# Softmax row sums in a vision transformer block: read from the exponentials and inverted small, or spread and inverted large

**Trace summary.** One profiled execution on the slowest core, in us unless ns is written; L12 is line 12 of the kernel. 1 busy time (PEld: TensorE's weight loads), 2 busy tenths in 40 slices (PEclk: granted clock), 3 DMA queues, 4 the chain that ended last, 5 costly groups with the idle time before them and its releaser, 6 DMA issues.

```text
span 439.2 us, 7371 instructions; the slowest of 8 cores (427.6 to 439.2 us)
## 1 busy us (share of the span) xinstructions
PE 362.4 (83%) x2534; PEld 309.7 (71%) x2534; DVE 319.5 (73%) x986; ACT 189.0 (43%) x492; POOL 111.3 (25%) x138
## 2 busy tenths in 40 slices
PE   6678898785787789977997699797997987777797
PEld 4677786664666568856886588686786776677696
DVE  0468999799798957999599669976899945434231
ACT  1044567762436747623366376432465550023000
POOL 1110231210112327430013256400113653014420
PEclk9969898899795879999798699876998699899989
DMA  7991221000000018000000073000000810000810
GB/s 206 244 325 31 56 83 48 10 0 1 1 2 0 2 26 195 1 1 2 0 1 1 1 173 76 2 0 1 0 1 2 206 44 0 0 2 14 204 32 27
DMA packets 13749, 22.24 MB, mean 51 GB/s; under 512 B 2378, under 2 KB 10700, under 8 KB 13456
## 3 DMA queue, kind: packets, MB, share of 16 engines
q1 hardware_dynamic: 13712, 21.77, 18.7%
HBM read 10.93 MB, written 1.20 MB: 28 GB/s over the span
## 4 chain that ended last, share of the span: by engine, by line
PE 42%; DVE 42%; ACT 7%; issue 4%; DMA 2%; POOL 1%; SPq 1%; DVEq 0%; ACTq 0%; POOLq 0%
DVE bank L891 16%; PE bank L1110 11%; PE bank L1268 8%; DVE bank L909 6%; DVE neg_max L901 6%; PE bank L1119 4%; PE bank L1210 4%; PE bank L1175 4%; PE bank L1284 4%; PE bank L1163 2%; PE bank L1191 2%; ACT xn L636 2%; ACT probs L686 2%; DVE stats L826 2%; DVE k L871 1%
## 5 line engine op out<-in xcount | busy, mean ns | idle before, releaser
L891 DVE SCALAR_TENSOR_TENSOR bank<-masks,diff,bank 98x140 f32<-98x140 uint8 (+2 forms) x576 | 150.5, 337 | 10.3 <-PE bank L1163 10.3
L686 ACT ACTIVATE probs<-bank,neg_max 98x196 f32<-98x196 f32 x192 | 71.5, 429 | 74.2 <-DVE neg_max L901 73.9
L1110 PE MATMUL bank<-x2t,w_fc 128*128 128x392 f32 x280 | 69.6, 395 | 9.3 <-DVE xt L842 6.3
L1268 PE MATMUL bank<-w_out,hid 128*98 128x192 f32 x336 | 63.9, 343 | 11.1 <-DVE o L911 6.3
L1268 PEld LDWEIGHTS bank<-w_out,hid 128*98 128x98 f32 x336 | 56.4, 175 | 14.9 <-DVE o L911 7.0
L1110 PEld LDWEIGHTS bank<-x2t,w_fc 128*128 128x128 f32 x280 | 55.8, 216 | 12.3 <-DVE xt L842 6.9
L1175 PE MATMUL bank<-ident,probs 98*98 98x98 f32 x384 | 55.1, 270 | 7.3 <-ACT probs_t L696 7.1
L696 ACT COPY probs_t<-bank 98x392 f32<-98x392 f32 x96 | 47.2, 491 | 28.6 <-PE bank L1175 28.4
L901 DVE TENSOR_REDUCE neg_max<-bank 98x2 f32<-98x392 f32 x96 | 54.4, 566 | 3.3
L574 POOL TENSOR_TENSOR hid<-hid 128x392 f32<-128x392 f32 x42 | 35.1, 838 | 70.0 <-ACT hid L725 69.9
L1175 PEld LDWEIGHTS bank<-ident,probs 98*98 98x98 f32 x384 | 39.8, 137 | 18.2 <-ACT probs_t L696 7.6
(11 more groups left out here) (98 smaller groups left out, 388.7 us busy)
## 6 DMA issues: line engine op xcount, KB each, us to landing
late_gates<-comb_t SPq DMA_DIRECT2D x28, 196.0 KB, 3.3
x<-in_x SPq DMA_DIRECT2D x16, 294.0 KB, 4.4
late_gates<-comb_t SPq DMA_DIRECT2D x24, 98.0 KB, 3.1
hid<-in_w_fc SPq DMA_DIRECT2D x1, 1792.0 KB, 9.9
w_out<-in_w_out SPq DMA_DIRECT2D x1, 1344.0 KB
out<-x SPq DMA_DIRECT2D x8, 147.0 KB
w_tok<-comb_t SPq DMA_DIRECT2D x4, 196.0 KB, 2.8
w_tok<-comb_t SPq DMA_DIRECT2D x8, 98.0 KB, 2.5
```

The source lines that it names most:

```text
L686: last = nc.scalar.activation(probs[:, U % PROB_BUFS, e, half, :], scores[0:HALF, half * TOKENS:(half + 1) * TOKENS], ACT.Exp, bias=neg_ma ...
L891: nc.vector.scalar_tensor_tensor(out=sc, in0=masks[:, half, m, lo:hi], scalar=diff[:, 2 * img + half, of:of + 1], in1=sc, op0=ALU.mult, op ...
L1110: last = nc.tensor.matmul(out_ap, left[0:rows], right[0:rows], start=i == 0, stop=i == len(terms) - 1)
L1268: last = nc.tensor.matmul(to[0:HALF, second * C:(second + 1) * C], tile[:, t * HALF:(t + 1) * HALF], weights, start=i == 0, stop=i == len( ...
```

**Timings so far.**

| | before |
|---|---|
| median of three runs | 439.94 us |
| the profiled execution | 440.96 us, span 439.2 us |
| spans of the eight cores | 427.6 to 439.2 us |
| TensorE, VectorE busy | 362.4 us (83%), 319.5 us (73%) |
| ScalarE, GpSimd busy | 189.0 us (43%), 111.3 us (25%) |
| chain that ended last, by engine | TensorE 42%, VectorE 42%, ScalarE 7% |
| granted TensorE clock of this core | 0.895 of full speed |

**Computes.**

```python
attn = jnp.einsum('bhid,bhjd->bhij', q, k)
lookup = jnp.einsum('bhid,dm->bhim', q, rpe_w)
bias = jnp.take_along_axis(lookup, rp_bucket[None, None, :, :], axis=3)
attn = jax.nn.softmax(attn + bias, axis=-1)
out = jnp.einsum('bhij,bhjd->bhid', attn, v)
out = out.transpose(0, 2, 1, 3).reshape(B, N, C)
return out @ proj_w.T + proj_b
```

**Patch.** The exponentials give out their row sums as they are made (`accum_out`), into a table of 98 rows by 48 (four token halves, twelve heads). At slot 0 of the next pair VectorE inverts this table at once, ScalarE copies it to 32 equal columns a head, and TensorE transposes it into three banks, one a group, in the places where the spread sums stood; VectorE then multiplies `o` by them. The matrix of ones and zeros and its load go. The column of ones in `v` stays.

```diff
--- before.py
+++ after.py
@@ -181,13 +181,13 @@
     if part and 0 <= U < ALL_UNITS and U % 2:
         keys.append(("out", U // 2))
     if 0 <= f < PAIRS:
-        chain = {(SUMS_AT, 1): [("sums", f, 0), ("sums", f, 1)],
+        chain = {(INV_AT, 1): [("inv", f, 0), ("inv", f, 1)],
                  (PROJ_AT, 0): [("proj", f, 0)], (PROJ_AT, 1): [("proj", f, 1)],
                  (X2T_AT, 1): [("x2t", f, 0), ("x2t", f, 1)], (HIDDEN_AT, 1): [("shared", f, n) for n in range(SHARED)],
                  (LOGITS_AT, 0): [("logits", f)], (COMB_AT, 1): [("combt", f)]}
         keys += chain.get((s, part), [])
-        if (s, part) == (SUMS_LAST_AT, 0):
-            last.append(("sums", f, 2))
+        if (s, part) == (INV_LAST_AT, 0):
+            last.append(("inv", f, 2))
     if part:
         if p < PAIRS and s == V_AT[1]:
             keys.append(("v", p, 1))
...
@@ -309,6 +308,9 @@
         zeros = sb("zeros", [1, 128])
         probs_rows = sb("probs", [128, PROB_BUFS, 2, 2, TOKENS])
         neg_max = sb("neg_max", [HALF, PROB_BUFS, 2, 2])
+        prob_sum = sb("prob_sum", [HALF, 2, TILES, HEADS])
+        inv_sum = sb("inv_sum", [HALF, TILES, HEADS])
+        inv_wide = sb("inv_wide", [HALF, TILES, HEADS, SLOT])
         probs_t = sb("probs_t", [HALF, SPREAD_BUFS, 2, 2 * TOKENS])
         o = sb("o", [128, 2, GROUPS, PT])
 
...
@@ -429,7 +431,7 @@
                 engine.wait_ge(probst_in, 2 * n[0] + n[1] + 1)
             elif kind == "out":
                 engine.wait_ge(o_in, n[0] + 1)
-            elif kind == "sums":
+            elif kind == "inv":
                 engine.wait_ge(o_normed, GROUPS * n[0] + n[1] + 1)
             elif kind == "proj":
                 engine.wait_ge(h2_ready, 2 * n[0] + n[1] + 1)
...
@@ -677,6 +679,7 @@
 
             def exponentials(U, e):
 
+                pair, img, hp = unit(U)
                 scores = at("scores", 2 * U + e)
                 act.wait_ge(max_ready, 2 * U + e + 1)
 
...
@@ -685,8 +688,16 @@
                 for half in range(2):
                     last = nc.scalar.activation(
                         probs[:, U % PROB_BUFS, e, half, :], scores[0:HALF, half * TOKENS:(half + 1) * TOKENS], ACT.Exp,
-                        bias=neg_max[:, U % PROB_BUFS, e, half:half + 1])
+                        bias=neg_max[:, U % PROB_BUFS, e, half:half + 1],
+                        accum_out=prob_sum[:, pair % 2, 2 * img + half, 2 * hp + e:2 * hp + e + 1])
                 last.then_inc(probs_ready, 1)
+
+            def inv_widened(f):
+
+                act.wait_ge(inv_ready, f + 1)
+                if f:
+                    act.wait_ge(inv_spread, GROUPS * f)
+                nc.scalar.copy(inv_wide[:], inv_sum[:].unsqueeze(3).to_broadcast([HALF, TILES, HEADS, SLOT])).then_inc(inv_wide_in, 1)
 
             def probst_out(U, jt):
 
...
@@ -740,6 +751,8 @@
                     exponentials(S, 0)
                 if 0 <= S - 1 < ALL_UNITS:
                     probst_out(S - 1, 0)
+                if chain and s == INV_AT:
+                    inv_widened(f)
                 if S == 0:
                     qk_high(0, 1)
                 if chain and s == LOGITS_AT:
...
@@ -904,11 +917,10 @@
 
             def o_norm(f, g):
 
-                dve.wait_ge(sums_ready, GROUPS * f + g + 1)
-                sums, rows = at("sums", f, g)[:, 0:PT], o[:, f % 2, g, :]
-                nc.vector.reciprocal(sums, sums).then_inc(inverse_in, 1)
-                dve.wait_ge(inverse_in, GROUPS * f + g + 1)
-                nc.vector.tensor_tensor(rows, rows, sums, ALU.mult).then_inc(o_normed, 1)
+                dve.wait_ge(inv_spread, GROUPS * f + g + 1)
+                rows = o[:, f % 2, g, :]
+                dve.wait_ge(o_in, OGROUPS * f + GROUPS + g + 1)
+                nc.vector.tensor_tensor(rows, rows, at("inv", f, g)[:, 0:PT], ALU.mult).then_inc(o_normed, 1)
 
             def h2_from(f, b):
 
...
@@ -1034,11 +1046,15 @@
                 if S < ALL_UNITS:
                     bias(S, 0)
                     row_max(S, 0)
+                if chain and s == INV_AT:
+
+                    dve.wait_ge(probs_ready, 2 * UNITS * (f + 1))
+                    nc.vector.reciprocal(inv_sum[:], prob_sum[:, f % 2]).then_inc(inv_ready, 1)
                 if S == 0:
                     qk_low(0, 1)
                 for pair, g in qk_due(S - 1):
                     qk_low(pair, g)
-                if chain and s == SUMS_AT + 1:
+                if chain and s == INV_AT + 1:
                     o_norm(f, 0)
                     o_norm(f, 1)
                 if chain and s == PROJ_AT + 1:
...
@@ -1056,7 +1072,7 @@
                 if S < ALL_UNITS:
                     bias(S, 1)
                     row_max(S, 1)
-                if chain and s == SUMS_LAST_AT:
+                if chain and s == INV_LAST_AT:
                     o_norm(f, 2)
                 if q < PAIRS and s == LN1_AT:
 
...
@@ -1194,16 +1210,20 @@
                             start=jt == 0, stop=jt == 1)
                 last.then_inc(pv_done, 1)
 
-            def sums_spread(f, g):
-
-                pe.wait_ge(o_in, OGROUPS * f + GROUPS + g + 1)
-                if g == 0:
+            def inverse_spread(f, g):
+
+                pe.wait_ge(inv_wide_in, f + 1)
+                to = taken("inv", f, g)
+                for t in range(TILES):
+                    last = nc.tensor.transpose(to[:, t * HALF:(t + 1) * HALF],
+                                               inv_wide[:, t, 4 * g:4 * g + 4, :].rearrange("q e d -> q (e d)"), ident[0:HALF, 0:HALF])
+                last.then_inc(inv_spread, 1)
+
+            def projection(f, b):
+
+                pe.wait_ge(o_normed, GROUPS * (f + 1))
+                if f == 0 and b == 0:
                     pe.wait_ge(late_w_in, 16 * len(late_loads))
-                nc.tensor.matmul(taken("sums", f, g)[:, 0:PT], sum_rows[:], o[:, f % 2, g, :], start=True, stop=True).then_inc(sums_ready, 1)
-
-            def projection(f, b):
-
-                pe.wait_ge(o_normed, GROUPS * (f + 1))
                 to = taken("proj", f, b)
                 for t in (2 * b, 2 * b + 1):
                     for g in range(GROUPS):
...
@@ -1291,9 +1311,9 @@
                 p, s = divmod(S, UNITS)
                 f, q = p - 1, p + 1
                 if 0 <= f < PAIRS:
-                    if s == SUMS_AT:
-                        sums_spread(f, 0)
-                        sums_spread(f, 1)
+                    if s == INV_AT:
+                        inverse_spread(f, 0)
+                        inverse_spread(f, 1)
                     if s == PROJ_AT:
                         projection(f, 1)
                     if s == X2T_AT:
...
@@ -1345,8 +1365,8 @@
                     second_chunk(*chunk)
                 if (S, 0) in PATCHES_AT:
                     patch_products(*PATCHES_AT[S, 0])
-                if 0 <= S // UNITS - 1 < PAIRS and S % UNITS == SUMS_LAST_AT:
-                    sums_spread(S // UNITS - 1, 2)
+                if 0 <= S // UNITS - 1 < PAIRS and S % UNITS == INV_LAST_AT:
+                    inverse_spread(S // UNITS - 1, 2)
 
                 if 0 <= S - 1 < ALL_UNITS:
                     probs_transposed(S - 1, 1)
```

More of the change, by code:

```diff
@@ L62 @@
 VALUE_LAG = 2
-SUMS_AT, SUMS_LAST_AT, PROJ_AT, X2T_AT, HIDDEN_AT, LOGITS_AT, COMB_AT = 0, 2, 3, 4, 5, 6, 7
+INV_AT, INV_LAST_AT, PROJ_AT, X2T_AT, HIDDEN_AT, LOGITS_AT, COMB_AT = 0, 2, 3, 4, 5, 6, 7
 TILES_AT = {(6, 0): (0,), (6, 1): (1,), (7, 0): (2, 3), (7, 1): (4,), (8, 0): (5,), (9, 0): (6, 7), (10, 0): (8,), (11, 0): (9,),
@@ L281, in vit_kernel @@
         low_rows = sb("low_rows", [128, 2])
-        sum_rows = sb("sum_rows", [128, 128])
         expert_no = sb("expert_no", [HALF, TILES, EXPERTS])
@@ L374, in vit_kernel @@
         pv_done, o_in = sem("pv_done"), sem("o_in")
-        sums_ready, inverse_in, o_normed = sem("sums_ready"), sem("inverse_in"), sem("o_normed")
+        inv_ready, inv_wide_in, inv_spread, o_normed = sem("inv_ready"), sem("inv_wide_in"), sem("inv_spread"), sem("o_normed")
         proj_ready, h2_ready = sem("proj_ready"), sem("h2_ready")
@@ L406, in vit_kernel @@
         mask_loads = [(masks_raw[half], a["masks"][:, half]) for half in range(2)]
-        late_loads = [(sum_rows[:], a["sum_rows"]), (expert_no[:], a["expert_no"]), (w_proj[:], a["w_proj"]), (b_rt[:], a["b_rt"]), (w_out[:], a["w_out"])]
+        late_loads = [(expert_no[:], a["expert_no"]), (w_proj[:], a["w_proj"]), (b_rt[:], a["b_rt"]), (w_out[:], a["w_out"])]
         def plain(ap):
@@ L1195, in values @@
                 last.then_inc(pv_done, 1)
-            def sums_spread(f, g):
-                pe.wait_ge(o_in, OGROUPS * f + GROUPS + g + 1)
-                if g == 0:
-                    pe.wait_ge(late_w_in, 16 * len(late_loads))
-                nc.tensor.matmul(taken("sums", f, g)[:, 0:PT], sum_rows[:], o[:, f % 2, g, :], start=True, stop=True).then_inc(sums_ready, 1)
+            def inverse_spread(f, g):
```

(3 more changed lines are left out.)

**Effect.** Faster: a run takes 8.8% less time than it did.

The changed kernel takes 401.10 us (median of 4 runs, 400.48 to 403.76), against 440.37 us for the kernel before (median of 4): a ratio of 0.9125, 95% interval 0.9065 to 0.9185. Some executions on eight cores are disturbed on one half of the chip and take longer; ratios and intervals leave them out (one of the four of the changed kernel, two of the four of the first experiment, one of the four of the last).

The account below looks back on a forecast made before the run. The prediction took VectorE to bound the kernel at the turn between image pairs. Its sum was 440 - 17 (gain that stays) + 2 (ScalarE's copies and row sums) = 425 us; likeliest 424 us, range 414 to 434 us.

Parts of the forecast that it names:

- up to 25 us leave the path: At turns between pairs and in the tail: VectorE's reciprocals fall from 31.3 to 1.4 us, freeing up to 25 us.
- Only two thirds stay, 17 us: At the turns: TensorE's queued products then bound the time, so about 17 us of the gain stay.
- The tail gives a quarter of the gain: Of up to 25 us leaving the path, three quarters lie between pairs and the rest in the tail.
- TensorE's own work hardly changes: On TensorE: 9 us of old spreading go, 48 transposes at 270 ns at most bring up to 13 us.
- ScalarE's widening copies and row sums cost 2 us: On ScalarE: four copies of about 1.2 us and 192 row sums, mostly off the path, together take off 2 us.
- the 24 us expected: On ScalarE: 192 row sums at half the fixed 0.25 us of an instruction add 24 us of work.
- The strongest way to a slower kernel: Between maxima and transposes: row sums cost 48 us, three quarters on the path, giving 459 us; chance of slower 0.05.

Follow-up runs that it names:

- the first experiment: The kernel before with its twelve reciprocals left out and the rest of the old path kept: 402.95 and 405.33 us in the two comparable runs.
- the last: The changed kernel without the row sums from the exponentials, the table holding ones set once: 399.84 us, ratio to the kernel before 0.9056.

**Why the prediction was right on the side and wrong in size.**

The main cause first: the twelve reciprocals of 128x392 on VectorE (2611 ns each) stood on the path nearly whole (at full clock and with these instructions alone left out, the second turn took 19.6 us in place of 26.1, 6.5 us less for 7.8 us of reciprocals), and the idle time that they gave TensorE made its clock fall to half, which slowed the work queued behind. Leaving out only these twelve instructions took the kernel from 440.9 to 403 to 405 us; putting them back into the changed kernel brought 441.4 us. By a sum that is in part an estimate, nearly 10 us of the 39.3 us gained are the clock and the rest, some 29.5 us, mostly the reciprocals' own time; the prediction had 17 us. (A turn is the first three attention units of an image pair, in which the sums of the pair before are inverted; the tail is all behind the first row maxima of the last unit.)

- *VectorE bounds the turns between image pairs; 31.3 us of reciprocals become 1.4 us; up to 25 us leave the path.* Right in kind. The small reciprocal took 445 ns, not 350, 1.8 us in all, so 29.5 us went. With the clock full in both kernels, the second and third turn fell from 26.1 us (for the third, in the kernel with TensorE's idle time filled) to 19.35 us, 6.7 us each for the 7.4 us of VectorE time saved. The 25 us, from the 6% that the reciprocals held of the chain, were somewhat low as a measure of the direct part, some 29.5 us by the sum above.
- *Only two thirds stay, 17 us, because TensorE is idle for just 6.5 us in the 14 us from 98 to 112 and its queued products then bound the time.* This is the step that failed: at full clock 6.7 of the 7.4 us saved in a turn came back, not two thirds. The busy time of TensorE was taken as work that stays. A part of it was the same work at half clock: over the first turn TensorE was busy for 17.99 of 25.54 us before and for 13.98 of 15.84 us after. The window also ended at 112 us, just when the backlog began: TensorE was idle for 5.06 us until 111.83 and the slow work stood behind the window. The granted clock of 0.89 in its row was not read. TensorE does become the limit at the later turns (18.99 of 19.35 us busy), but only after 6.7 us had come back.
- *The clock was left out of the sum.* This is the missing term. The granted clock was 0.86 to 0.87 in four of the five stretches at and behind the turns before, and 1.00 in all after. With useless matmuls put into TensorE's idle time, and all reciprocals kept, the kernel took 430.7 us in place of 440.0 (ratio 0.979), 8.0 us of it at and behind the second and third turn: 1.6 us in the third turn, and 3.2 and 3.2 us in the units behind the two, which by the change had shrunk by 3.0 and 3.2 us. At the first turn the price is an estimate of 1.7 to 1.9 us, from a run in which 5.2 us of the useless work stood on the path. That makes nearly 10 us of the 39 us.
- *The tail gives a quarter of the gain.* It gave 8.8 us of 39.3 (86.5 to 77.7 us), more than the 7.4 us of VectorE time saved in it. The clock has a part in that too: before, twelve products of the projection took 3.19 us behind idle time that the third reciprocal made, and the next twelve 2.11 us; over the tail the granted clock of the slowest core was 0.96 before and 0.98 after. How much of the 8.8 us that is was not separated. With the reciprocals alone left out the tail was 80.9 us, but 76.1 and 76.2 us on the two cores whose clock stayed at 1.00 in it. So the 3.2 us between 80.9 and 77.7 are no measure of the new path; whether inverses that no longer wait for `o` gain anything is not shown.
- *TensorE's own work hardly changes, 9 us go and up to 13 us come.* The sign was wrong: 9.3 us went and 5.4 us came. The mean of 270 ns for one transpose is its length from start to end, and transposes overlap in the pipeline; busy time over count was the number to use, 55.1 us over 384, 143 ns, and gave 6.9 us.
- *ScalarE's widening copies and row sums cost 2 us.* About right. A copy took 1.50 us, not 1.2, and a row sum is an instruction of 207 ns, 39.8 us in all. ScalarE's busy time rose by 15.1 us for the sums, less than the 24 us expected, as a read overlaps the exponential next to it. Without the sums the kernel took 399.8 us, some 1 us less, within the uncertainty. The strongest way to a slower kernel, these reads on the path, did not happen: ScalarE was idle between exponentials anyway, waiting for VectorE's maxima (47.9 us of idle time in all before its exponentials after the change).

**What to carry to other kernels.**

When a long instruction of another engine starves TensorE, read the granted clock just behind the idle time: its busy time there may be half clock, and then it is no floor for the time after a change. Price such a stall as its own length on the path, plus what the work queued behind it loses at half clock. A reciprocal (or any costly function) belongs on the distinct numbers, ahead of spreading them: 98x48 took 445 ns where 128x392 took 2611 ns three times.

**What the runs showed of the hardware.**

- The clock fell behind idle times of 2.3 us as well as 5.1 us, and not each time. In the kernel before, the same wait of 2.27 us in the second turn was followed by 1.87 us for ten matmuls, and in the third by 3.52 us for the same ten. The timeline of TensorE in the trace before:

```profile
192.46 1.87 PE L1268 MATMUL bank<-w_out,hid 128*98 128x192 f32 x10 [2.27 <-DVE o L911]
...
283.79 3.52 PE L1268 MATMUL bank<-w_out,hid 128*98 128x192 f32 x10 [2.27 <-DVE o L911]
```

- Much of the difference between cores of one execution comes from this: in the kernel before, the three units behind the second turn took 24.8 us on five cores, at a granted clock of 0.86, and 21.6 us on three, at 1.00.
- An exponential that gives out its row sum is two instructions, and the second overlaps the first. The Trainium skill ("ScalarE: Activation LUTs", What it computes) says that an ACTIVATE can give an accumulator output; the timeline after shows its price:

```profile
101.38 0.42 ACT L689 ACTIVATE probs<-bank,neg_max 98x196 f32<-98x196 f32 x1 [0.43 <-DVE neg_max L914]
101.70 0.19 ACT L689 ACTIVATION_READ_ACCUMULATOR probs<-bank,neg_max 98x1 f32 x1
101.79 0.41 ACT L689 ACTIVATE probs<-bank,neg_max 98x196 f32<-98x196 f32 x1
```

The reads add up to 39.8 us, but ScalarE's busy time rose by only 21.1 us (189.0 to 210.1), of which 6.0 us are the widening copies: 15.1 us for 192 sums, 79 ns each. Leaving the sums out took 15.7 us off it (210.1 to 194.4), 82 ns each.
